# The last stage's weight turns and its first two quads are placed beside the last two attention groups

### What does this kernel compute?

```python
# x: (8, 1024, 256); 16 heads of 16; feed-forward width 704
def attn(x):
    xn = layernorm(x) * ln_g + ln_b
    q, k, v = heads(xn @ w_qkv.T + b_qkv)
    probs = softmax(causal(q @ k.T / 4) / 0.1) * clip(sigmoid(xn @ w_ent.T + b_ent), 0.1, 2)
    return (merge(probs @ v) @ w_out.T + b_out) * 0.1

def fp4_linear(x, w):                 # both sides rounded to FP4, blocks of 16 along the last axis
    return einsum('bsk,nk->bsn', fp4_quant_dequant(x), fp4_quant_dequant(w))

def ffn(x):
    h = silu(fp4_linear(x, w_gate)) * fp4_linear(x, w_up)
    return fp4_linear(h, w_down)

x = layernorm(x + attn(x))
x = layernorm(x + ffn(x))
```

### What does the change do?

The queries and keys of three of the four group slots now lie in one tile, and in the slots that the last groups have left, the turned weights, the output weights and the buffers of the first quads are placed. The loads of the output weights, the bias and the residual of quads 0 and 1 are issued in the attention groups 29 and 30. TensorE does the 14 moves two to a unit, from unit 15 of group 30 to unit 1 of group 31, through the three PSUM banks of the maxima pieces, and VectorE copies them out. TensorE then projects quad 0 at unit 5 and quad 1 at unit 12 of the last group. GpSimd does the copies of both quads that ScalarE did, and at the end of the attention stage VectorE and GpSimd take quad 0 through norm and quantisation and quad 1 up to the factors of its norm. The last stage begins one turn of its pipeline later, and inverts the last sequence's sums inside that turn.

```diff
--- before.py
+++ after.py
@@ memory and semaphores @@
+        hold = sb("hold", [P, 2 * LOADED, GH, S], BF16)
...
+        env.update(first, **places(hold))
...
-            qp = [c.enter_context(nc.sbuf_tensor(f"qp{g}", [P, GH, S], BF16)) for g in range(LOADED)]
-            kp = [c.enter_context(nc.sbuf_tensor(f"kp{g}", [P, GH, S], BF16)) for g in range(LOADED)]
+            qp = [hold[:, 2 * g] for g in range(LOADED)]
+            kp = [hold[:, 2 * g + 1] for g in range(LOADED)]
...
+OUT_FIRST = 2
+
+
+def places(hold):
+
+    def at(slot, col, n, dt=F32):
+        return hold[:, slot].rearrange("p j t -> p (j t)").bitcast(dt)[:, col:col + n]
+
+    def mat(slot, col, k, n):
+        return at(slot, col, k * n).rearrange("p (k n) -> p k n", k=k)
+
+    wdT, small = IT * H, 2 * TT
...
+    out = dict(wgT=mat(0, 0, KH, I), bo=at(0, KH * I, H), wuT=mat(1, 0, KH, I), woT=mat(1, KH * I, KH, H),
...
+               xy=at(4, 0, TT * H), xm=at(4, TT * H, TT * H), aT=at(5, 0, TT * H), xq=at(5, TT * H, TT * H))
...
@@ attention @@
+        MOVES = moves(env)
+        TURNS_FROM, TURNS_A_UNIT = 15, 2
+        OUT_AT = {5: 0, 12: 1}
+
+        def turns(G, u):
+
+            k = TURNS_A_UNIT * ((G - NGROUP + 2) * NUNIT + u - TURNS_FROM)
+            return range(max(k, 0), max(0, min(k + TURNS_A_UNIT, len(MOVES))))
...
+                    if G == NGROUP - 3:
+                        sp.wait_ge(pv_done, NSET * G)
+                        sp.dma_start(woT, env["w_outT"].rearrange("(k p) n -> p k n", p=P)).then_inc(env["wo_in"], 16)
+                        sp.dma_start(bo, env["b_out"].to_broadcast([P, H])).then_inc(env["bo_in"], 16)
+                    if G == NGROUP - 2:
+                        sp.wait_ge(pv_done, NSET * G)
+                        for m in range(OUT_FIRST):
+                            sp.dma_start(xres[:, m], x_q[m]).then_inc(env["fx_in"][m], 16)
...
+                def turn_weights(k):
+
+                    if k == 0:
+                        pe.wait_ge(wq_ready, WSTEPS)
+                        pe.wait_ge(piece_max, NGROUP * NOPS)
+                        pe.wait_ge(mT_ready, NGROUP)
+                    if k >= BANKS:
+                        pe.wait_ge(env["w_ready"], k - BANKS + 1)
+                    at = 0
+                    for col, w, n in MOVES[k][0]:
+                        mm = pe.transpose(MX[k % BANKS][0:w, at:at + n], wraw[0:n, col:col + w], ident[0:n, 0:n])
+                        at += n
+                    mm.then_inc(env["w_turned"], 1)
+
+                def project_out(m):
+                    if m == 0:
+                        pe.wait_ge(env["wo_in"], 16)
+                        pe.wait_ge(env["w_ready"], len(MOVES))
+                    pe.wait_ge(env["aT_ready"], m + 1)
+                    for p in range(2):
+                        if 2 * m + p >= BANKS:
+
+                            pe.wait_ge(env["x1_ready"], 2 * m + p - BANKS + 1)
+                        for t in (2 * p, 2 * p + 1):
+                            for k in range(KH):
+                                at = k * QUAD + t * P
+                                mm = pe.matmul(MX[(2 * m + p) % BANKS][:, (t % 2) * H:(t % 2 + 1) * H], aT[:, at:at + P],
+                                               woT[:, k], start=(k == 0), stop=(k == KH - 1))
+                        mm.then_inc(env["op_ps"], 1)
...
+                        for k in turns(G, u):
+                            turn_weights(k)
+                        if G == NGROUP - 1 and u in OUT_AT:
+                            project_out(OUT_AT[u])
...
+                    if G == NGROUP - 2:
+                        act.wait_ge(env["bo_in"], 16)
+                        act.mul(bo, bo, OUT_SCALE).then_inc(env["bo_ready"], 1)
...
+                def add_bias(m):
+                    pool.wait_ge(env["fx_in"][m], 16)
+                    for t in range(TT):
+                        pool.tensor_tensor(xres[:, m, t], xres[:, m, t], bo, ALU.add).then_inc(env["biased"], 1)
+
+                def take_aT(m):
+                    pool.tensor_copy(aT, attn[:, TT * m:TT * (m + 1)].rearrange("p t h -> p (t h)")
+                                     ).then_inc(env["aT_ready"], 1)
+
+                xy, xq = env["xy"], env["xq"]
+                pool.wait_ge(env["bo_ready"], 1)
+                add_bias(0)
+                pool.wait_ge(env["biased"], TT)
+                pool.wait_ge(pv_done, NSET * (NGROUP - 1))
+                take_aT(0)
+                pool.wait_ge(env["op_ps"], 2)
+                take_aT(1)
+                pool.wait_ge(env["aT_ready"], 2)
+                add_bias(1)
+                pool.wait_ge(env["xi_ready"], 1)
+                pool.tensor_tensor(in_blocks(xy), attn[:, 0:TT].rearrange("p t (k b) -> p (t k) b", b=BLOCK),
+                                   over_blocks(env["xi"], NXB), ALU.mult).then_inc(env["xy_ready"], 1)
+                pool.wait_ge(env["xr_done"], 1)
+                pool.tensor_tensor(in_blocks(xq), in_blocks(xy), over_blocks(env["xs"], NXB), ALU.mult
+                                   ).then_inc(env["xq_ready"], 1)
...
+                def take_weights(k):
+                    srcs, dst, rows = MOVES[k]
+                    dve.wait_ge(env["w_turned"], k + 1)
+                    dve.tensor_copy(dst, MX[k % BANKS][0:rows, 0:sum(n for _, _, n in srcs)]).then_inc(env["w_ready"], 1)
...
+                def first_sum(m):
+                    dve.wait_ge(env["biased"], TT * (m + 1))
+                    for p in range(2):
+                        dve.wait_ge(env["op_ps"], 2 * m + p + 1)
+                        dst = xres[:, m, 2 * p:2 * p + 2]
+                        dve.scalar_tensor_tensor(out=dst, in0=MX[(2 * m + p) % BANKS][:].rearrange("p (t h) -> p t h", h=H),
+                                                 scalar=OUT_SCALE, in1=dst, op0=ALU.mult, op1=ALU.add
+                                                 ).then_inc(env["x1_ready"], 1)
+
+                def factors(m):
...
+                first_sum(0)
+                factors(0)
+                dve.wait_ge(env["factors_ready"], 1)
+                for t in range(TT):
+                    dve.tensor_scalar(attn[:, t], xres[:, 0, t], rstd[:, t:t + 1], nmr[:, t:t + 1], ALU.mult, ALU.add
+                                      ).then_inc(env["x2_ready"], 1)
+                dve.wait_ge(env["x2_ready"], TT)
+                block_scales(dve, attn[:, 0:TT].rearrange("p t (k b) -> p (t k) b", b=BLOCK), env["xs"], env["xi"],
+                             env["xi_ready"], Chain(dve, env["xscale_step"], 0))
+                first_sum(1)
+                factors(1)
+                dve.wait_ge(env["xy_ready"], 1)
+                dve.scalar_tensor_tensor(out=xm, in0=xy, scalar=-1.0, in1=xy, op0=ALU.mult, op1=ALU.max
+                                         ).then_inc(abs_done, 1)
+                dve.wait_ge(abs_done, 1)
+                dve.tensor_scalar(xm, xm, C_ROUND, None, ALU.mult).then_inc(env["xm_ready"], 1)
+                dve.wait_ge(env["xm_ready"], 1)
+                to_grid(dve, xy, xm, env["xr_done"], Chain(dve, env["xgrid_step"], 0))
...
@@ feed_forward @@
-            for n in range(-FIRST, 1):
+            for n in range(1 - FIRST, 1):
...
+        def done(n):
+
+            return isinstance(n, int) and n == 1 - FIRST
...
-                sp.dma_start(woT[:], env["w_outT"].rearrange("(k p) n -> p k n", p=P)).then_inc(wo_in, 16)
-                sp.dma_start(bo[:], env["b_out"].to_broadcast([P, H])).then_inc(bo_in, 16)
-                load(0, 0)
...
                         turn_xq(n + 1)
-                    if has(n, 2):
+                    if has(n, 2) and not done(n):
                         project_out(n + 2, 1)
-                    if isinstance(n, int) and n == -FIRST:
-                        turn_weights(range(BEFORE_SUM, len(MOVES)))
-                        for k in (DVE_MOVES[-1], ACT_MOVES[-1]):
-                            wait_taken(pe, k)
...
-                take_aT(0)
-                act.wait_ge(bo_in, 16)
-                act.mul(bo[:], bo[:], OUT_SCALE).then_inc(bo_ready, 1)
-                for k in ACT_MOVES:
-                    act.activation(*turned(act, k), ACT.Copy).then_inc(w_ready[0], 1)
...
-                pool.wait_ge(bo_ready, 1)
-                add_bias(0, 0, 0)
...
+                    if has(n, 2) and not done(n):
                         first_sum(n + 2, half)
                     if has(n):
 
                         grid_h(n, TT - 1)
-                    factors(n, half)
+                    if not done(n):
+                        factors(n, half)
                     for t in range(TT):
                         if has(n, 1):
                             product(n + 1, t)
                         if has(n, 2) and t == 0:
                             scales_x(n + 2)
+                        if done(n) and t == 0:
+                            dve.wait_ge(sums_in, 16 * B)
```

(111 more changed lines are left out.)

### What did one profiled run look like?

The page is one execution under the profiler, slowest core; times in us unless marked ns, Lnnn a source line. Parts: engine busy times, 40 slices in busy tenths (PEclk is TensorE's granted clock), DMA queues, the critical chain, the costliest instruction groups (busy, mean ns, idle before and its releaser), DMA issues. The chain is left out here.

```text
span 1848.9 us, 31210 instructions
## 1 busy us (share of the span) xinstructions
PE 1733.9 (94%) x10436; PEld 937.5 (51%) x10436; DVE 1485.2 (80%) x4723; ACT 958.7 (52%) x1300; POOL 622.9 (34%) x737
## 2 busy tenths in 40 slices
PE   6988999999999999999999999579999999999997
PEld 3555543434434444443434443346666666666665
DVE  7688678888888888888888883278888888888875
ACT  3544556666666666666666667323333343333331
POOL 7766621011020010200101001245655545555543
PEclk9999999999999999999999999699999999999998
DMA  5887645355464654636456431200010000010001
GB/s 173 237 233 208 190 92 92 68 88 93 63 100 69 103 85 71 101 66 101 83 77 94 71 72 31 72 12 12 24 40 28 23 23 23 23 45 23 11 12 35
DMA packets 141795, 141.77 MB, mean 77 GB/s; under 512 B 52704, under 2 KB 106080, under 8 KB 141664
## 3 DMA queue, kind: packets, MB, share of 16 engines
q1 hardware_dynamic: 141664, 140.12, 37.4%
HBM read 87.89 MB, written 42.99 MB: 71 GB/s over the span
## 5 line engine op out<-in xcount | busy, mean ns | idle before, releaser
L300 DVE CUSTOM_DVE_ANT_0 masked<-mx,future 128x512 bf16<-128x512 f32 (+3 forms) x1464 | 733.8, 552 | 123.5 <-PE mx L272 115.9
L1015 ACT ACTIVATE pt<-st 128x1024 f32<-128x1024 f32 (+2 forms) x640 | 581.3, 940 | 305.5 <-PE st L960 209.7
L272 PE MATMUL mx<-kp,qp 96*128 96x512 bf16 (+3 forms) x1464 | 381.6, 328 | 18.3 <-DVE mneg L300 12.5
L957 PE MATMUL st<-qp,kp 99*128 99x512 bf16 (+3 forms) x1536 | 394.3, 327 | 1.6 <-ACT pt L1015 0.5
L976 PE MATMUL oo<-pt,vg 128*32 128x512 f32 (+3 forms) x3072 | 314.0, 496 | 0.7 <-ACT pt L1015 0.7
L272 PEld LDWEIGHTS mx<-kp,qp 96*128 96x128 bf16 x1464 | 121.8, 97 | 314.9 <-DVE mneg L300 223.0
L960 PE MATMUL st<-identb,future 128*128 128x128 bf16 x1024 | 195.4, 220 | 0.0
L321 POOL CAST mparts<-mneg 128x32 bf16<-128x32 f32 x32 | 6.7, 209 | 555.3 <-DVE mneg L309 544.9
L1384 PE MATMUL psum<-wdT,hT 128*128 128x256 f32 (+1 forms) x768 | 190.3, 390 | 0.0
L957 PEld LDWEIGHTS st<-qp,kp 99*128 99x128 bf16 x1536 | 147.9, 98 | 81.2 <-ACT pt L1015 16.4
L1361 PE MATMUL psum<-wgT,xqT 128*128 128x352 f32 x512 | 164.1, 463 | 13.8 <-DVE h L1635 6.6
(11 more groups left out here) (122 smaller groups left out, 2079.3 us busy)
## 6 DMA issues: line engine op xcount, KB each, us to landing
qk_parts<-parts SPq DMA_DIRECT2D x128, 192.0 KB, 2.9
qp<-qk_parts SPq DMA_DIRECT2D x192, 128.0 KB, 5.4
kp<-qk_parts SPq DMA_DIRECT2D x192, 128.0 KB, 7.5
attn<-in_x SPq DMA_DIRECT2D x16, 512.0 KB, 5.4
v_gated<-vp SPq DMA_DIRECT2D x16, 512.0 KB, 3.8
vraw<-v_gated SPq DMA_DIRECT2D x32, 256.0 KB, 4.6
attn<-oT SPq DMA_DIRECT2D x256, 32.0 KB
rs<-inverse_sums SPq DMA_DIRECT2D x32, 256.0 KB
```

What stands on the lines that cost most here:

```text
L272: mm = pe.matmul(bank[:, at:at + w], env["qp"][g][0:ROWS, j, qt * P:(qt + 1) * P], env["kp"][g][0:ROWS, j, k0:k0 + w], start=True, stop=True)
L300: dve.tensor_tensor_reduce(out=env["masked"][:, bank_of(e), at:at + w], in0=bank[:, at:at + w], in1=mask, scale=-1.0, scalar=-MASKED, op0= ...
L957: mm = pe.matmul(at, kp[g][0:ROWS + MROWS, j, kt * P:(kt + 1) * P], qp[g][0:ROWS + MROWS, j, q0:q0 + w], start=True, stop=not diag)
L1015: act.activation(pt[:, s % RING, heads[0]:heads[-1] + 1, 0:w], unit(u), ACT.Exp, scale=EXP_SCALE).then_inc(exp_done, 1)
```

### What were the times without the change?

| | |
|---|---|
| median of 3 (lowest to highest) | 1849.12 us (1848.21 to 1849.19) |
| profiled execution, its own time | 1850.69 us |
| profiled execution, span | 1848.9 us |
| TensorE matmul, busy | 1733.9 us (94%) |
| VectorE, busy | 1485.2 us (80%) |
| ScalarE, busy | 958.7 us (52%) |
| GpSimd, busy | 622.9 us (34%) |

### Faster or slower?

The edit saved 1.2% of the run time.

The kernel went from 1849.15 us to 1826.94 us (medians of 4 runs each), a ratio of 0.9875 with a 95% interval of 0.9864 to 0.9887: 22.2 us faster. The profiled execution took 1827.54 us, its span 1825.6 us.

A forecast was written before the change was run, and what follows sets the result against it. The prediction took a serial 38.0 us prologue of the last stage as the bound: attention closes about 18 us later, the first gate product comes 17 us earlier, a slower clock may take 1 us, giving 1833 us, range 1825 to 1842.

The forecast's parts named there:

- 38.0 us prologue: Start of the last stage, 1165.98 to 1203.99 us: nearly all leaves it, about 4 us to turn and copy stays.
- price on TensorE: Last two attention groups: 36 transposes and 16 projection matmuls cost 16.1 us, about 2 vanish in gaps; matmuls end 14 later.
- close of the attention stage: End of attention: quad 0's sizes, rounding and quantisation end last, near 1180 us, about 18 us later; scatter's issue hidden.
- first gate product at 1187: Last stage: the first gate product stands near 1187 us, 17 us earlier than before; all later work shifts with it.
- The 2 us to cross and the 4 us to turn and copy: Between attention's close and first gate product: some 2 us to enter the last stage, 4 us to turn and copy quad 0.
- The clock: Start of the last stage: a slower clock after TensorE's wait may take 1 us.
- way to the other side: Last group, unit 5: late copy or load stalls in-order TensorE, quad chain falls behind attention, 1855 us; slower given 0.05.

The follow-up runs named there:

- the changed kernel's repeat: The changed kernel with nothing further edited, timed and profiled again beside the kernel with 30 idle transposes: 1829.83 us, ratio 0.9876 to the kernel before.

### Why the forecast of 1833 us held, and which of its terms were off

The measured 1826.94 us lies inside the forecast range of 1825 to 1842, and 6 us under its middle.

**The main cause: the first quads' walk from engine to engine left the serial start of the last stage.** The prediction said that nearly all of a 38.0 us prologue (1165.98 to 1203.99 us) would leave the path and be paid for by a longer attention. So it was: the first gate and up product (below, gate product) now stands 3.3 us behind the first row of the last stage (1176.18 to 1179.46), and it was 38 us behind it before. With only the two quads and their loads beside the last groups and the weights turned in the last stage as of old, the kernel took 1829.67 us beside 1849.55 of the kernel before, 0.9896 (0.9879 to 0.9912): nearly the whole of the 22.2 us. Counted from an instruction near 1087 us, ahead of anything that was edited, its profile has 738.4 us to the end, the full change 739.0 and 738.8 in two profiles, and the kernel before 761.9. With only the weight turns moved it took 1849.55 us, ratio 1.0002: nothing. For TensorE the quads' walk was mostly waiting (before the change it stood idle for 13.6 us until quad 0 was turned at 1197.73 us), and beside the attention it goes on while TensorE has other work and VectorE and GpSimd have none. The turns are TensorE's own work. Moved into a stage where TensorE is full (19.25 of 20 us busy in the earlier trace rows) they lengthen it by 4.0 us; what they took in the open was 6.61 us, and behind them there the granted clock was 1.00 and the first gate product took 5.00 us, not the 7.0 to 7.9 of the full change. The prediction gave the gain to the prologue as one piece and did not part the two. TensorE's row behind the wait, in the kernel before:

```profile
1197.73 1.97 PE L1347 MATMUL psum<-ident,xq 128*128 128x128 f32 x8 [13.61 <-POOL xq L1521]
```

**The price on TensorE was put too high: 16.1 us less 2 of gaps, measured 10.3** (the start of the attention's last copy out of PSUM, 1161.50 to 1171.84; 10.7 counted from that common instruction). The failing step is to multiply a count by the mean duration of one instruction, 279 ns for a transpose (both rows lie between 1240 and 1260 us, where the granted clock was 1.00). Matmuls follow each other before they end: the row that this was taken from gives 2.6 us busy for 18 of them, 0.144 us each, and its neighbour 4.6 us for 20 of the 128x256 products, 0.23 each. 36 transposes are then 5.2 us, not 10.0. The projections went the other way: each of these f32 products stands as two instructions in the trace (L1094 x32 for 16 in the program), so the two quads have 32, not 16, and 32 x 0.23 = 7.4 us, not 6.1. The sum, 12.6 less the 2 us of gaps, is 10.6. The single parts agree: the turns alone lengthened the attention by 4.0 us, the quads alone by 6.7.

**The close of the attention stage was put down to the wrong engine.** The prediction let quad 0's quantisation end last, near 1180 us, with the scatter's issue hidden behind it. It ended at 1174.24 us: quad 1 was projected at 1159.06 us where about 1167 was counted, and the work behind that took what was put down for it (5.1 us for sum and factors, 4.5 for sizes and rounding, 1.9 on GpSimd). SyncE issued the last scatter until 1175.43, and the stage closed on that, 4.34 us after the attention's last copy began, as before (4.33). With the five transfers of that scatter shared between two engines the last stage began 0.79 us sooner behind the copy, though the quantisation was unchanged. The forecast had the first gate product at 1187; it began at 1179.46. Of these 7.5 us, 4.6 are the close (1175.43 for 1180) and 2.0 the crossing and the turning of quad 0 (4.0 us for 6); the rest is that 1180 and 6 were rounded up to 1187. The 2 us to cross and the 4 us to turn and copy were the author's estimates; no run shows them. What the runs showed in their place: from the end of SyncE's issue to the first turning 1.37 us (1175.43 to 1176.80; in the kernel before 0.79, 1165.09 to 1165.88), and from there to the first gate product 2.66 us (to 1179.46; in the kernel before, turning and copy of quad 0 took 2.60, 1197.73 to 1200.33).

**The clock was put too low, at 1 us.** That 1 us was the author's estimate. The kernel before shows the effect, and at its turning of quad 0 about this size: TensorE had no work from 1184.2 to 1197.7 us, the granted clock was 0.50 from 1190.00 to 1199.50, and that turning took 1.97 us, where quad 1's took 1.04 at 1.00 (at 1237.93). In the changed kernel TensorE had no work from 1171.8 to 1176.8 us, the granted clock was 0.50 in the stretch from 1177 to 1182, the turning took 1.97 us again, and the first gate product took 7.96 us in place of 5.0: 3.0 us lost (2.0 in a second profile). In the kernel before, the low clock lasted beyond the turning (0.52 from 1197.70 to 1203.90 us), but there the projection of quad 1's second half, which now lies in the attention, stood in it (3.62 us), and the first gate product behind it took 4.99 us. With 30 transposes that nobody reads placed over the crossing the clock stayed at 1.00 and the product took 5.00 us; that is shown. That the whole kernel then gets 2 to 3 us faster is not: two timings gave 1827.15 us and, beside the changed kernel's 1829.83, 1826.58, and in the profiles of that second timing the fifth gate product stood only 0.2 us sooner behind the attention's last copy, as a later low stretch cost time there (it fell on the projection of quad 2) and none in the other profile (it fell on the fourth gate product).

Together: the first gate product 24.5 us earlier where 17 were forecast, 3.0 lost where 1 was, and 21.6 us kept where 16 were. The mechanism held; the middle came within 6 us partly because the clock, put too low, took back 2 us of the 7.5 by which the first gate product was put too late. The forecast's way to the other side, 1855 us with TensorE stalled at unit 5 of the last group for want of quad 0's copy, didn't come: GpSimd made that copy at 1144.76 us, and TensorE reached the projection at 1147.68. That ready work stands behind a waiting one on TensorE, on which this way rests, can be seen in the kernel before: the second half of quad 1's projection comes behind the turning of quad 0 in the program and waits for nothing of its own, the copy that it reads had ended at 1181.89, and it began at 1199.49, behind that turning and its wait of 13.61 us.

### What carries over to other kernels?

A serial start of a stage is worth moving where it is a walk from engine to engine that leaves them idle, and the place for it is beside work that leaves those engines free; work of the very engine that is full in the new place gains little, here nothing that could be seen. Price pipelined matmuls by a group's busy time over its count, not by the mean duration of one (here 0.144 us and 279 ns), and count instructions, not calls (here 32 and 16). At a crossing look for what closes the stage (here the issue of five transfers) and for what the idle time does to the first products after it (here 7.94 us in place of 5.00).

### What did the runs show of the hardware that was not expected?

- Executions of the same instructions drift: a pair of exponentials near 1087 us, ahead of anything that was edited, lay between 1083.97 and 1090.70 us in eight profiles. Differences smaller than this are better read from a common mark in the trace than from a few times: from the mark to the end, the two profiles of the changed kernel have 739.0 and 738.8 us, though their marks lie 4.05 us apart.
- A clock drop can be free or not by its place alone: the fourth gate product of the last stage at the low clock (0.75 from 1206.50 to 1213.30 us in the changed kernel's repeat) took 6.69 us and the idle stretch behind it 2.8 us, at the full clock (1.00 from 1203.40 to 1208.50 in its first profile) 5.00 and 4.5, 9.5 us either way; where the drop fell on the projection behind them instead (0.54 from 1213.00 to 1216.40), that took 3.52 us in place of 1.96.
- Transposes of the identity that nobody reads kept the granted clock at 1.00 over a crossing at which it otherwise fell to 0.50.
